# Attention and FP4 feed-forward block on eight cores: output projection from 16-bit halves, layer-norm roots through ScalarE, first and last chunk cut differently, gate squares ahead, weight loads on a second queue

## The diff under test

- The output projection runs as three 16-bit products per tile. ScalarE scales and splits Wo (`wo_split`), GpSimd forms its low half; the turned rows are split as well, by VectorE for the row tiles 0 and 1 and by GpSimd for 2 and 3.
- Row sums come out of the residual adds (an accumulated output), sums of squares out of a Square on ScalarE (`spread`); the roots of the first norm are a Sqrt on ScalarE with one correction step on VectorE in both halves. In the second norm rows 0 and 1 use Newton steps on VectorE that are spread over the last turns, row tiles 2 and 3 a Sqrt.
- The first chunk has seven turns (six halves, then a full one) instead of eight halves. The last chunk has eight halves instead of one full turn and six halves. The rows 2 and 3 are transposed one turn earlier.
- Between full turns the next turn's gate square stands ahead of the present turn's `inter_high`.
- The last two down products go row tile by row tile.
- The first half of the q, k, v weights is loaded from ScalarE's DMA queue, not SyncE's. The OR of the decoding works on 32-bit words.

```diff
 SCORE_SHIFT = GROUP * E / D / SCORE_SCALE
+O_SCALE = 8.0
+ATT_SCALE = SCORE_SCALE / (O_SCALE * W_SCALE)
 
 
 C_IDENT = 0
...
 BOTH = ((0, HALF_ROWS), (HALF_ROWS, TB))
-HALF_TURNS_FROM = 1
-TURNS = ([(0, nt, lo, hi) for lo, hi in BOTH for nt in range(NT)] +
+HALF_TURNS_FROM = 0
+FIRST_HALVES = 3
+TURNS = ([(0, nt, lo, hi) for lo, hi in BOTH for nt in range(FIRST_HALVES)] + [(0, nt, 0, TB) for nt in range(FIRST_HALVES, NT)] +
          [(c, nt, 0, TB) for c in range(1, CHUNKS - 1) for nt in range(NT)] +
          [(CHUNKS - 1, nt, 0, TB) for nt in range(HALF_TURNS_FROM)] +
          [(CHUNKS - 1, nt, lo, hi) for lo, hi in BOTH for nt in range(HALF_TURNS_FROM, NT)])
...
+def downs_of_row(rt):
+
+    if rt >= TT // 2:
+        return downs_before(LAST - 2) + 2 * (rt - TT // 2 + 1)
+    return downs_before(last_turn(CHUNKS - 1, rt * P)) + rt + 1
+
...
+def squared_ahead(turn):
+
+    return 0 < turn < LAST and all(hi - lo == TB for _, _, lo, hi in TURNS[turn - 1:turn + 1])
 
...
         @block.sync
         def _(sp):
-            def load_weights(c, k):
-                sp.dma_start(wraw[:, c, k, :], wqkv_d[c, k]).then_inc(wraw_loaded[c][k], 16)
+            def load_weights(k):
+                sp.dma_start(wraw[:, 1, k, :], wqkv_d[1, k]).then_inc(wraw_loaded[1][k], 16)
 
             for k in range(KT):
                 sp.dma_start(xs[:, k, :], xblk[:, k * TB:(k + 1) * TB]).then_inc(x_loaded[k], 16)
-                load_weights(0, k)
...
+            def wo_low(_):
+
+                pool.wait_ge(wo_hi, 1)
+                nc.gpsimd.tensor_tensor(wo_halves[:, 1], wo, wo_halves[:, 0], ALU.subtract).then_inc(wo_lo, 1)
+
+            def turned_low(rt):
+
+                pool.wait_ge(ot_kept, rt - TT // 2 + 1)
+                nc.gpsimd.tensor_tensor(ot[:, rt % 2, 1, :], ot32[:, rt % 2, :], ot[:, rt % 2, 0, :],
+                                        ALU.subtract).then_inc(ot_lo_pool, 1)
...
+            def wo_split(k):
+
+                if k == 0:
+                    act.wait_ge(wo_loaded, 16)
+                    act.wait_ge(value_ready, 2)
+                    act.wait_ge(job_ready, QK_JOBS)
+                nc.scalar.activation(wo[:, k, :], wo[:, k, :], ACT.Copy, scale=W_SCALE).then_inc(wo_scaled, 1)
+                act.wait_ge(wo_scaled, k + 1)
+                last = nc.scalar.activation(wo_halves[:, 0, k, :], wo[:, k, :], ACT.Copy)
+                if k == KT - 1:
+                    last.then_inc(wo_hi, 1)
+
             def turned(rt):
                 act.wait_ge(sum_ready, rt + 1)
                 ge(act, att_ready, rt - 1)
-                nc.scalar.activation(ot[:, rt % 2, :], row_bank[rt], ACT.Copy).then_inc(ot_ready, 1)
+                nc.scalar.activation(ot[:, rt % 2, 0, :], row_bank[rt], ACT.Copy, scale=O_SCALE).then_inc(ot_hi, 1)
+                if rt >= TT // 2:
+                    nc.scalar.activation(ot32[:, rt % 2, :], row_bank[rt], ACT.Copy, scale=O_SCALE).then_inc(ot_kept, 1)
...
+            def spread(n):
+
+                norm, rt = divmod(n, TT)
+                act.wait_ge(mean_ready, n + 1)
+                nc.scalar.activation(row_bank[rt], rows[:, rt, :], ACT.Square, bias=stat[:, S_MEAN + rt:S_MEAN + rt + 1],
+                                     accum_out=stat[:, S_SQUARES + rt:S_SQUARES + rt + 1]).then_inc(spread_ready, 1)
+
+            def deviation(of_rows, norm):
+
+                act.wait_ge(spread_ready, norm * TT + of_rows.stop)
+                nc.scalar.activation(stat_of(S_DEV, of_rows), stat_of(S_SQUARES, of_rows), ACT.Sqrt,
+                                     bias=stat[:, S_EPS:S_EPS + 1], scale=4.0 / HID).then_inc(deviation_ready, 1)
+
+            def last_deviation():
+
+                act.wait_ge(last_moments_ready, 1)
+                nc.scalar.activation(stat[:, S_DEV + 3:S_DEV + 4], stat[:, S_LAST + 7:S_LAST + 8], ACT.Sqrt,
+                                     bias=stat[:, S_EPS:S_EPS + 1], scale=4.0).then_inc(deviation_ready, 1)
...
             for k in range(KT):
+                nc.scalar.dma_start(wraw[:, 0, k, :], wqkv_d[0, k]).then_inc(wraw_loaded[0][k], 16)
+            for k in range(KT):
                 act.wait_ge(x_loaded[k], 16)
                 nc.scalar.activation(xt[:, 0, k, :], xs[:, k, :], ACT.Copy).then_inc(x_hi, 1)
                 weights_high(0, k)
...
-                gate_square(t)
+                if not squared_ahead(t):
+                    gate_square(t)
+                for step, n in SCALAR_MIDDLE.get(t, ()):
+                    steps[step](n)
                 for u in units_of_turn(t - 1)[-1:]:
                     weight_high(u)
                 tanh(t)
                 for step, n in SCALAR_BETWEEN.get(t, ()):
                     steps[step](n)
+                if squared_ahead(t + 1):
+                    gate_square(t + 1)
                 inter_high(t)
                 for u in units[:-1]:
                     weight_high(u)
-            deviation(0, 2)
+            table_of(ACT.Sqrt)
             for rt in (0, 1):
                 standardise(rt)
-            deviation(1, 2)
-            standardise(3)
+            spread(TT + 2)
+            deviation(range(2, 3), 1)
+            last_deviation()
+            standardise(2)
...
-            def moments(rt, psum, scale):
-
-                own.done(nc.vector.scalar_tensor_tensor(rows[:, rt, :], psum, scale, rows[:, rt, :], ALU.mult, ALU.add))
-                own.done(nc.vector.bn_stats(stat[:, 6 * rt:6 * rt + 6], rows[:, rt, :]))
-                nc.vector.memset(scratch, 0.0)
-                own.done(nc.vector.bn_aggr(stat[:, 24 + 2 * rt:26 + 2 * rt], stat[:, 6 * rt:6 * rt + 6]))
-
...
             def first_norm(half):
-                if half == 0:
-                    refined_root(0, 1)
-                    shift(0).then_inc(x1_shift_ready, 1)
-                else:
-                    inverse_root(1)
-                    for rt in (2, 3):
-                        own.wait(but=1 - rt % 2)
-                        standardise(rt).then_inc(x1_ready, 1)
-
-            def add_ffn(half):
...
+                of_rows = range(2 * half, 2 * half + 2)
+                variance(of_rows, 0)
+                refined_root(of_rows, half + 1)
+                shift(of_rows).then_inc(x1_shift_ready, 1)
...
+            def last_rows():
+
+                add_ffn(range(2, 3))
+                dve.wait_ge(down_ready, downs_of_row(3))
+                own.done(nc.vector.scalar_tensor_tensor(rows[:, 3, :], down[3], 1.0 / (INTER_SCALE * FFN_SCALE), rows[:, 3, :],
+                                                        ALU.mult, ALU.add))
+                own.tick(nc.vector.bn_stats(stat[:, S_LAST:S_LAST + 6], rows[:, 3, :]))
+                variance(range(2, 3), 1)
                 own.wait(but=1)
...
+                nc.vector.bn_aggr(stat[:, S_LAST + 6:S_LAST + 8], stat[:, S_LAST:S_LAST + 6]).then_inc(last_moments_ready, 1)
...
+                dve.wait_ge(deviation_ready, 3)
+                reciprocal(2)
...
+                dve.wait_ge(deviation_ready, 4)
+                reciprocal(3)
+                own.wait(but=1)
...
                 own.wait()
...
+                refine(3)
+                own.wait()
+                nc.vector.tensor_scalar(rows[:, 3, :], rows[:, 3, :], stat[:, S_LAST + 6:S_LAST + 7],
+                                        stat[:, S_ROOT + 3:S_ROOT + 4], ALU.subtract, ALU.mult).then_inc(out_ready, 1)
...
+            def turned_low(rt):
+
+                dve.wait_ge(ot_hi, rt + 1)
+                nc.vector.scalar_tensor_tensor(ot[:, rt % 2, 1, :], row_bank[rt], O_SCALE, ot[:, rt % 2, 0, :],
+                                               ALU.mult, ALU.subtract).then_inc(ot_lo, 1)
...
-                own_dq.tick(nc.vector.tensor_tensor(bits, bits, sign, ALU.bitwise_or))
+                own_dq.tick(nc.vector.tensor_tensor(bits.bitcast(I32), bits.bitcast(I32), sign.bitcast(I32), ALU.bitwise_or))
...
                 if rt == 0:
-                    pe.wait_ge(wo_loaded, 16)
-                pe.wait_ge(ot_ready, rt + 1)
-                for kt in range(KT):
-                    last = nc.tensor.matmul(row_bank[rt], ot[:, rt % 2, kt * P:(kt + 1) * P], wo[:, kt, :],
-                                            start=kt == 0, stop=kt == KT - 1)
+                    pe.wait_ge(wo_lo, 1)
+                if rt < TT // 2:
+                    pe.wait_ge(ot_lo, rt + 1)
+                else:
+                    pe.wait_ge(ot_kept, rt - TT // 2 + 1)
+                for a, h in HALVES:
+                    if a == 1 and rt >= TT // 2:
+                        pe.wait_ge(ot_lo_pool, rt - TT // 2 + 1)
+                    for kt in range(KT):
+                        last = nc.tensor.matmul(row_bank[rt], ot[:, rt % 2, a, kt * P:(kt + 1) * P], wo_halves[:, h, kt, :],
+                                                start=(kt == 0 and a + h == 0), stop=(kt == KT - 1 and a == 1))
                 last.then_inc(att_ready, 1)
...
-            down_product(LAST - 2)
```

(103 more changed lines are left out.)

100 lines of the change are left out of this document (62 added, 38 removed).

## The program it belongs to

```python
x = hidden_states                                   # (2, 2048, 512) fp32
q, k, v = x@Wq.T+bq, x@Wk.T+bk, x@Wv.T+bv           # 16 query heads, 8 key heads, 32 wide
q, k = rotary(q), rotary(k)
feat = lambda t: concat(sin(p), cos(p)) / sqrt(32)  # p = (t / |t|) @ R.T
att = einsum(feat(q), feat(k), v)                   # per token, summed over heads (no softmax)
x = layernorm(x + att@Wo.T + bo)
Wg, Wu, Wd = dequant_fp4(...)                       # 4-bit codes, one scale for 32 weights
h = gelu_tanh(x@Wg.T) * (x@Wu.T)                    # 4096 wide
out = layernorm(x + h@Wd.T)
```

## The kernel as it stood

| | before |
|---|---|
| median of 3 runs | 358.68 us |
| profiled execution: its time / span of the slowest core | 358.85 / 357.1 us |
| spans of the 8 cores | 352.3 to 357.1 us |
| TensorE busy (share of span) | 342.7 us (96%) |
| VectorE busy | 311.7 us (87%) |
| ScalarE busy | 179.3 us (50%) |
| GpSimd busy | 27.8 us (8%) |
| chain that ended last | VectorE 46%, TensorE 25%, issue 17%, ScalarE 7%, DMA 2%, SyncE's queue 2% |

### One profiled run, no edit

The page is one execution under the profiler, slowest core; times in us unless marked ns, Lnnn a source line. Parts: engine busy times, 40 slices in busy tenths (PEclk is TensorE's granted clock), DMA queues, the critical chain, the costliest instruction groups (busy, mean ns, idle before and its releaser), DMA issues.

```text
span 357.1 us, 5191 instructions; the slowest of 8 cores (352.3 to 357.1 us)
## 1 busy us (share of the span) xinstructions
PE 342.7 (96%) x1870; PEld 194.2 (54%) x1870; DVE 311.7 (87%) x626; ACT 179.3 (50%) x277; POOL 27.8 (8%) x21
## 2 busy tenths in 40 slices
PE   7999999999989999999999999999999999999990
PEld 2468679699666744444444444444444444455760
DVE  2399799899898999999999999999999999999565
ACT  4384556635436545544465454446545444654343
POOL 3200781700000000000000000000000000000000
PEclk9995999999999999999999999999999999999996
DMA  6986000005101333322313332232433223220003
GB/s 139 277 245 224 1 31 2 1 4 170 62 32 48 111 107 107 130 70 108 117 60 117 120 118 81 98 117 68 112 116 119 85 92 119 62 85 2 0 2 117
DMA packets 17545, 32.86 MB, mean 92 GB/s; under 512 B 1904, under 2 KB 2288, under 8 KB 17392
## 3 DMA queue, kind: packets, MB, share of 16 engines
q1 hardware_dynamic: 17520, 32.53, 29.0%
HBM read 31.48 MB, written 1.05 MB: 91 GB/s over the span
## 4 chain that ended last, share of the span: by engine, by line
DVE 46%; PE 25%; issue 17%; ACT 7%; DMA 2%; SPq 2%; ACTq 0%; DVEq 0%
DVE weights L766 9%; PE bank L927 8%; DVE zone_c L808 5%; DVE zone_a L777 4%; PE bank L938 4%; PE bank L953 4%; PE bank L908 3%; DVE zone_d L783 3%; DVE zone_c L801 3%; DVE zone_c L812 3%; DVE fp_bits L759 3%; DVE weights L777 2%; ACT codes L444 2%; DVE zone_b L777 2%; ACT zone_c L464 2%
## 5 line engine op out<-in xcount | busy, mean ns | idle before, releaser
L953 PE MATMUL bank<-x_transposed,zone_a 128*128 128x512 f16 (+1 forms) x360 | 64.8, 336 | 1.0 <-DVE zone_c L812 1.0
L953 PE MATMUL bank<-x_transposed,weights 128*128 128x256 f16 (+1 forms) x384 | 64.7, 326 | 0.9 <-issue 0.6
L493 ACT ACTIVATE zone_d<-zone_c 128x512 f16<-128x512 f32 (+1 forms) x39 | 21.6, 554 | 84.8 <-DVE zone_c L812 84.8
L766 DVE SCALAR_TENSOR_TENSOR weights<-fp_bits,scale_ring 128x1024 f32<-128x1024 fp8e5 x48 | 58.4, 1217 | 0.2
L953 PEld LDWEIGHTS bank<-x_transposed,weights 128*128 128x128 f16 x384 | 37.3, 98 | 28.0 <-issue 3.3
L953 PEld LDWEIGHTS bank<-x_transposed,zone_a 128*128 128x128 f16 x360 | 35.0, 98 | 30.0 <-issue 1.7
L953 PE MATMUL bank<-x_transposed,zone_b 128*128 128x512 f16 x192 | 42.7, 379 | 0.0
L963 PE MATMUL bank<-weights,zone_d 128*128 128x512 f16 x144 | 33.7, 379 | 0.0
L963 PE MATMUL bank<-zone_a,zone_d 128*128 128x512 f16 x144 | 33.2, 379 | 0.0
L801 DVE SCALAR_TENSOR_TENSOR zone_c<-zone_c,bank 128x512 f32<-128x512 f32 (+1 forms) x39 | 22.9, 588 | 10.2 <-ACT zone_c L464 10.0
L444 ACT ACTIVATE codes<-code_ring 128x512 uint8<-128x512 uint8 x48 | 29.7, 619 | 3.3 <-DMA code_ring<-codes 2.4
(11 more groups left out here) (101 smaller groups left out, 455.6 us busy)
## 6 DMA issues: line engine op xcount, KB each, us to landing
code_ring<-codes SPq DMA_DIRECT2D x48, 256.0 KB, 3.0
scale_ring<-scales SPq DMA_DIRECT2D x48, 256.0 KB, 2.7
zone_a<-wqkv SPq DMA_DIRECT2D x8, 256.0 KB, 9.6
zone_a<-xblk SPq DMA_DIRECT2D x4, 256.0 KB, 6.9
rows<-x_rows SPq DMA_DIRECT2D x1, 1024.0 KB, 15.1
wo_rows<-wo SPq DMA_DIRECT2D x1, 1024.0 KB, 17.6
out<-rows SPq DMA_DIRECT2D x4, 256.0 KB, 2.1
rotary_table<-table SPq DMA_DIRECT2D x1, 512.0 KB, 8.1
```

Of the source, the lines that this page charges most:

```text
L766: nc.vector.scalar_tensor_tensor(by_nibble(two(W32, u, UW)), by_nibble(two(BITS, u, UW).bitcast(F8)), FP4_BITS * FFN_SCALE, two(SCL, u, UC ...
L953: last = nc.tensor.matmul(ps[:, lo:hi], hidden_weight(c, m, kt, a, nt), xt[:, h, kt, lo:hi], start=(kt == 0 and a + h == 0), stop=(kt == K ...
```

## Timing with the edit

Change in run time: -2.4%.

The changed kernel takes 350.72 us (median) against 359.08 us for the kernel before in the same runs; the ratio is 0.976 with a 95% interval of 0.9729 to 0.9792, so it is 8.4 us faster by the medians. The profiled execution took 349.85 us; its cores span 346.5 to 347.8 us (before 352.3 to 357.1 us).

A forecast was written before the change was run, and what follows sets the result against it. TensorE was taken to set the pace from about 51 us to the last down product. From 358.7 us the forecast subtracted 3.4 (output projection), 1.5 (tail) and 1 (start), giving 352.8 us, range 349.0 to 356.5 us.

The forecast's parts named there:

- TensorE sets the pace, so the squares ahead count as zero: From about 51 us to the last down product: TensorE paces, VectorE close behind, so gate squares ahead gain zero.
- The shorter OR, counted as zero: In the same TensorE-paced stretch: the shorter OR takes nothing from TensorE, so its gain is zero.
- Output projection, 3.4 us less: Before the feed-forward: 24 16-bit matmuls take 5.14 us per pair of row tiles, 1.7 us less each, 3.4 in all.
- First chunk, zero give or take 1: Earlier transposes of rows 2 and 3: a stall of some 2 us may replace several smaller ones; zero, give or take 1.
- Tail, 1.5 us less: After the last matmul: roots of rows 0 and 1 done ahead, only row tile 3 left; 1.5 us less.
- Start, 1 us less because the codes come earlier: At the start: ScalarE waits 2.40 us for the first codes; moving weights out of that queue gains about 1 us.
- The way to the other side: First turns: extra splits and first norm queue on ScalarE and VectorE; TensorE stalls some 6 us more, ending at 359 us.

## Looking back

### Why the prediction was right, and which of its steps were wrong

The forecast was 352.8 us, within 349.0 to 356.5; 350.72 us was measured. Faster by over 2%, which it was, had been given a chance of 0.30. That the time fell into the range is in part luck. The forecast counted the gate squares ahead as nothing, and with all of the change but these squares the kernel took 357.25 us, above the range. The pace of TensorE and the start were wrong in kind.

**The main cause.** Between the head sums and the last down product two engines set the pace, and the change relieved both. VectorE needs the square of a turn's gate from ScalarE, and ScalarE ran it late; the change puts the next turn's square ahead of ScalarE's last step of the present turn. With the squares in their own turns the stretch takes 297.4 us in both kernels, whatever TensorE saves; with them ahead TensorE's own work sets its length. The stage sums on the mean core show it:

| head sums to the last down product | squares in their own turn | squares ahead |
|---|---|---|
| the rest as before | 297.4 us (43.38 + 253.99) | 296.55 us (43.38 + 253.17) |
| the rest of the change made | 297.4 us (40.00 + 257.44) | 291.95 us (40.00 + 251.95) |

So the shorter projection, the new cut of the chunks and the norm on ScalarE bought nothing in this stretch without the new place of the squares, and that place bought 0.8 us without them; together they bought 5.4 us. In the kernel with all but the squares TensorE was ahead by 3.4 us after the projection and by 2.4 us more after the first chunk, and lost it again between 270 and 320 us: 5.0 us of waits for VectorE's products, and some 0.7 us of lower clock on the mean core. The remaining gain is the tail (2.0 us) and the start of the slowest core (2.2 us in the profiled executions). What stays open is how much of those late waits comes from the last chunk, which now has eight half turns, since no run puts its old cut back; and no run has the shorter projection alone in the kernel before.

- **"TensorE sets the pace, so the squares ahead count as zero": wrong.** TensorE ran at its full rate (234 matmuls in 50 us), but between 148 and 257 us VectorE's products came only 0.2 to 1.8 us before TensorE took them up, and from 272 us on every second one just as it was needed. VectorE spent 8.0 us in the full turns waiting for squares that ScalarE ran late in its fixed order. The forecast read VectorE's 47.3 busy us of 50 as "close behind". Taking the squares back out of the changed kernel cost 6.5 us (357.25 us), with 5.0 us of TensorE waiting for VectorE. The page before had said it: the chain that ended last followed VectorE for 46% of the span and TensorE for 25%. The Trainium skill, "Perfetto Trace Analysis", section "Identifying the Most-Contended Engine", advises to optimise the engine of the highest occupancy first, with TensorE's headroom judged by its arithmetic or its weight loads and not by its matmul share. Here 5.8 us saved on TensorE moved this stretch by nothing while VectorE kept its waits, so the measurement decides for both engines.
- **The shorter OR, counted as zero: right in the count, but it is no shorter.** On 256 words of 32 bits it took 0.43 us, on 512 of 16 bits 0.43 us as well.
- **Output projection, 3.4 us less: right in its size.** The stage shrank from 43.38 to 40.00 us on every core, and with fp32 put back the kernel took 353.80 us, 3.1 us more, with a stage of 43.38 us. The old stage is 6.87 us for eight fp32 products of 512 columns, 0.86 us each or four times 0.214 us. The Trainium skill, "FP8 and Floating Point Precision", section "TensorE Precision Notes", counts four passes for a true fp32 product; the trace agrees. What the prediction missed is that the time comes back only while VectorE can follow.
- **First chunk, zero give or take 1: mis-sized.** Until the last down product of the first chunk is done the feed-forward took 45.64 us before and 43.22 after, 2.42 us less; TensorE's waits there went from 2.25 us to nothing. Later it lost some 0.4 us of this, so the whole feed-forward is 2.0 us shorter. The feared stall of about 2 us at the transposes of rows 2 and 3 did not come: ScalarE standardised the two row tiles from 93.64 to 95.14 us, and TensorE, done with its second half turn at 94.46, began the transposes at 94.49. The cut into six halves and a full turn carries 1.55 us of it: with eight halves in the changed kernel this stretch took 44.77 us, and the kernel 354.28 us. The other 0.87 us is about the wait at the transposes (0.85 us before).
- **Tail, 1.5 us less: right in kind, 2.0 us in size.** From the last down product to the end it is 6.61 us instead of 8.58 on the mean core. No run puts the old tail back alone.
- **Start, 1 us less because the codes come earlier: wrong reason.** The codes were narrowed at 15.26 instead of 16.72 us, but the blocks of x landed later (8.8 instead of 6.9 us from issue), and on the mean core the head sums start 0.2 us later. The slowest core gained 2.2 us, since none lost its clock between 25 and 40 us. With the weights on one queue again two cores did, and the kernel took 352.33 us; the other six started their head sums at 48.05 us in the mean, against 48.62 with two queues. The Trainium skill, "DMA: Bandwidth & Descriptors", section "Issuing engines are not separate DMA queues", says that issuing from several engines saves only the issuing itself, which is usually small; the cores that kept their clock agree. The slow core is common in the kernel before: in 23 of the 28 further timings that the ratios use some core has a mean clock of 0.977 to 0.981, as that core has, and the time is 358.3 to 360.5 us; in four no core is under 0.989, and it is 354.8 to 357.0 us.
- **The way to the other side,** in which ScalarE and VectorE queue up until TensorE stalls some 6 us in the first turns, did not happen. It is nearly what happened in the changed kernel without the squares ahead (5.0 us), but late in the feed-forward and for a wait that was counted as zero.

### What to carry to other kernels

An engine that runs at its full rate is not alone in setting the pace if the data of another engine arrive only just in time. Measure the margin between the two, and how it moves over the turns (here 0.5 us shrinking to nothing before, a steady 3.6 us after up to 257 us), and not only the busy share. When the chain of waits names the other engine, as it did here, look there; it does not always, for in the kernel without the squares ahead and with the units dealt evenly it named TensorE on seven of eight cores while TensorE waited 4.2 us for VectorE. A shortening on one engine and a wait removed on the other can be worth little by themselves (here nothing in the stretch, and 0.8 us) and 5.4 us together, so a change should be judged with both in place. A wait in a fixed order can sometimes be removed by moving one short instruction ahead, so that it runs when its input is ready and not when its turn comes.

### What the runs showed of the hardware that was not expected

The clock of single cores fell to 0.50 between 25 and 40 us while the profile has TensorE 97 to 100% busy, and such a core started its head sums 2.6 to 6 us later than the mean of the cores that kept theirs. With the first weights on SyncE's queue it was seen on 4 of 24 profiled cores: one of the kernel before (51.25 us), two of the changed kernel with one queue (52.00 and 50.69), one of the kernel before with the squares ahead (51.16). With two queues it was seen on 1 of 40 (54.01 us, in the kernel with the units dealt evenly). On core 0 before, the engine had gone through its first products with waits of 1.37 and 0.16 us for ScalarE's halves of the weights and was running matmuls of 64 columns when the clock fell; another core did much the same, with waits of 0.98 and 1.16 us, and kept its clock. In the changed kernel all eight have a low clock between 7 and 14 us instead (0.76 on the mean of that stretch), where TensorE waits some 3.6 us, until 9.2 us on core 4, for ScalarE's halves of the first loads. What sets off the later fall is open.

A short wait in the middle of the kernel can cost more than itself. In the changed kernel without the squares ahead TensorE waited 2.4 us on every core, up to 313 to 315 us; on four of them the granted clock then fell to 0.50 (0.66 in the mean of the next 5 us on core 1), 24 matmuls of 256 columns took 4.45 us instead of 2.78, and the feed-forward came out 1.4 us longer than on the other four. What decides which cores drop is not shown.
